# Loading the second half of W2 by index from fp32 in place of a bf16 copy in DRAM, in a fused attention and mixture-of-experts layer

## What was changed

Column chunk 5 of each expert (the second half of W2) is no longer converted. `we_bf` has five chunks in a row, and 60 conversions are spread as four to a head. In the slots, chunk 5 is loaded by index from the fp32 weights `we_t`, with a cast. As `we_t` holds all eight experts, the index is 128 rows higher (`w5ix`), and the bound is that of eight experts. The two experts that are loaded directly are handled as before.

```diff
-DS_OH, DS_ONP, DS_END = 15, 47, 65
+DS_OH, DS_ONP, DS_END = 15, 47, 66
...
-    s_we = nc.dram_tensor("we_bf", [6 * 128, MLP * 2], BF16, kind="Internal").ap()
+    s_we = nc.dram_tensor("we_bf", [6 * 128, 5 * 8192], BF16, kind="Internal").ap()
...
+    w5ix = nc.alloc_sbuf_tensor("w5ix", [128, NSEQ], U32)
...
         v.tensor_tensor(widx.ap(), wi_.ap(), ne_.ap(), ALU.add).then_inc(sem.dve_step, 1)
+        v.scalar_tensor_tensor(w5ix.ap(), wi_.ap(), 128.0, ne_.ap(), ALU.add,
+                               ALU.add).then_inc(sem.dve_step, 1)
...
     def pool_convert(g, j):
 
-        e = CV_ORDER[j // 12]
-        col = (j % 12) * 4096
+        e = CV_ORDER[j // 10]
+        col = (j % 10) * 4096
...
-    def pool_weights(g, n, c, lim_w):
+    def pool_weights(g, n, c, lims):
 
         gr = SEQ_SET[n]
+        lim_w, lim_f = lims
+        if c == 5:
+            g.indirect_dma_start(
+                wbuf(gr, c), None, d_we, bass.IndirectOffsetOnAxis(ap=A(w5ix, n, 1), axis=0),
+                element_offset=c * 8192, bounds_check=lim_f,
+                oob_is_err=False).then_inc(wls[gr][c], 16)
+            return
         g.indirect_dma_start(
             wbuf(gr, c), None, s_we, bass.IndirectOffsetOnAxis(ap=A(widx, n, 1), axis=0),
             element_offset=c * 8192, bounds_check=lim_w,
...
             for j in range(2):
-                pool_convert(g, 5 * h + j)
+                pool_convert(g, 4 * h + j)
             if h % 2 == 0 and h // 2 + 2 < 8:
                 g.wait_ge(sem.pe_blk, NB0 + 10 * h)
                 pool_v(g, h // 2 + 2)
-            for j in range(2, 5):
-                if 5 * h + j < 72:
-                    pool_convert(g, 5 * h + j)
+            for j in range(2, 4):
+                pool_convert(g, 4 * h + j)
...
-        g.wait_ge(sem.cv, 16 * 72)
+        g.wait_ge(sem.cv, 16 * 60)
```

More of the change, by code:

```diff
@@ L878, in dve_lists @@
         v.tensor_tensor(widx.ap(), wi_.ap(), ne_.ap(), ALU.add).then_inc(sem.dve_step, 1)
+        v.scalar_tensor_tensor(w5ix.ap(), wi_.ap(), 128.0, ne_.ap(), ALU.add,
+                               ALU.add).then_inc(sem.dve_step, 1)
         v.wait_ge(sem.pe_disp, 1)
         v.tensor_copy(dp_.ap(), bank(7)[:, 0:5 * NSEQ]).then_inc(sem.dve_step, 1)
-        v.wait_ge(sem.dve_step, 60)
+        v.wait_ge(sem.dve_step, 61)
         v.tensor_tensor(tok.ap(), A(dp_, 0, NSEQ), A(dp_, NSEQ, NSEQ),
@@ L887, in dve_lists @@
                         ALU.add).then_inc(sem.dve_step, 1)
-        v.wait_ge(sem.dve_step, 62)
+        v.wait_ge(sem.dve_step, 63)
         v.tensor_copy(gidx.ap(), tok.ap()).then_inc(sem.dve_step, 1)
@@ L1152, in pool_prog @@
     def pool_prog(g):
-        lim_w, lim_x, lim_y = g.to_reg(6 * 128 - 1), g.to_reg(TL - 1), g.to_reg(TL + 127)
+        lims = (g.to_reg(6 * 128 - 1), g.to_reg(NE * 128 - 1))
+        lim_x, lim_y = g.to_reg(TL - 1), g.to_reg(TL + 127)
         g.memset(ones_sq.ap(), 1.0).then_inc(sem.ones, 1)
@@ L1215, in pool_prog @@
         for c in range(4):
-            pool_next(g, 0, c, lim_w)
+            pool_next(g, 0, c, lims)
         g.wait_ge(sem.pe_xgT, 2)
@@ L1223, in pool_prog @@
         for c in range(2):
-            pool_weights(g, 1, c, lim_w)
+            pool_weights(g, 1, c, lims)
         g.wait_ge(sem.pe_xgT, 4)
@@ L1236, in pool_prog @@
         for c in range(2):
-            pool_next(g, 2, c, lim_w)
+            pool_next(g, 2, c, lims)
         g.wait_ge(sem.pe_h1, 2)
         for c in range(2):
-            pool_weights(g, 3, c, lim_w)
+            pool_weights(g, 3, c, lims)
         pool_scatter(g, 0, lim_y)
         for c in range(2, 4):
-            pool_next(g, 2, c, lim_w)
+            pool_next(g, 2, c, lims)
         g.wait_ge(sem.pe_w2, 4)
         for c in range(4, 6):
-            pool_weights(g, 1, c, lim_w)
+            pool_weights(g, 1, c, lims)
         pool_first(g, 1, 4)
@@ L1256, in pool_prog @@
                 g.wait_ge(sem.pe_h1, n + 1)
-                pool_weights(g, n + 2, 0, lim_w)
-                pool_weights(g, n + 2, 1, lim_w)
+                pool_weights(g, n + 2, 0, lims)
+                pool_weights(g, n + 2, 1, lims)
             pool_scatter(g, n - 1, lim_y)
@@ L1261, in pool_prog, with pool_next @@
                 for c in range(4, 6):
-                    pool_next(g, 2, c, lim_w)
+                    pool_next(g, 2, c, lims)
             if n + 2 < NSEQ:
                 g.wait_ge(sem.pe_h3, n + 1)
-                pool_weights(g, n + 2, 2, lim_w)
-                pool_weights(g, n + 2, 3, lim_w)
+                pool_weights(g, n + 2, 2, lims)
+                pool_weights(g, n + 2, 3, lims)
             if n < NSEQ - 1:
                 g.wait_ge(sem.pe_w2, 4 * n)
-                pool_weights(g, n + 1, 4, lim_w)
-                pool_weights(g, n + 1, 5, lim_w)
+                pool_weights(g, n + 1, 4, lims)
+                pool_weights(g, n + 1, 5, lims)
         pool_scatter(g, NSEQ - 1, lim_y)
-    def pool_next(g, n, c, lim_w):
+    def pool_next(g, n, c, lims):
         g.wait_ge(wls[SEQ_SET[n]][c], 16)
-        pool_weights(g, n, c, lim_w)
+        pool_weights(g, n, c, lims)
     def pool_bias(g, tt):
```

## The program it belongs to

```python
q, k, v = proj(Wq, bq), proj(Wk, bk), proj(Wv, bv)       # per head
q, k = _apply_rotary(q, cos, sin), _apply_rotary(k, cos, sin)
attn = softmax(einsum('bhqd,bhkd->bhqk', q, k) * scale)
out = einsum('bsd,ed->bse', attn @ v, Wo) + bo
x = _layernorm(x + out)
scores = sigmoid(x @ Wg.T) + bias
# the two highest scores of a token choose its experts; their weights are normalised
h1 = einsum('th,efh->tef', x, W1)
h3 = einsum('th,efh->tef', x, W3)
g = silu(h1) * h3 * expert_w[:, :, None]
x = _layernorm(x + einsum('tef,ehf->th', g, W2))
```

## The kernel as it stood

| | |
|---|---|
| time, median of 3 runs | 1862.31 us (1858.39 to 1904.15) |
| profiled execution, its own time | 1853.29 us |
| span of the slowest core (core 1); all cores | 1851.7 us; 1824.1 to 1851.7 us |
| mean granted TensorE clock, core 1 | 0.911 |
| busy: PE, DVE, ACT, POOL | 1508.9, 787.2, 635.6, 336.2 us |
| chain that ended last: PE, DMA | 65%, 19% |
| DMA busy in the 40 slices | 9999999999999999999999977798999699898339 |
| TensorE clock in the 40 slices | 8999999999989999899976997789998998989985 |
| `we_bf` conversions | 72 of 1024 KB (bytes written), 95.7 us from issue to landing |
| weight loads by index | 138 issued (72 `w_a`, 66 `w_b`) |
| HBM read, written | 607.03 MB, 121.63 MB |

### One profiled run, no edit

One profiled execution on the slowest core, in us unless ns is written; L12 is line 12 of the kernel. 1 busy time (PEld: TensorE's weight loads), 2 busy tenths in 40 slices (PEclk: granted clock), 3 DMA queues, 4 the chain that ended last, 5 costly groups with the idle time before them and its releaser, 6 DMA issues.

```text
span 1851.7 us, 24001 instructions; the slowest of 8 cores (1824.1 to 1851.7 us)
## 1 busy us (share of the span) xinstructions
PE 1508.9 (81%) x8305; PEld 784.9 (42%) x8305; DVE 787.2 (43%) x1101; ACT 635.6 (34%) x845; POOL 336.2 (18%) x363
## 2 busy tenths in 40 slices
PE   4799999999989799798843995569995996978950
PEld 2455555555445454455311443224442442434420
DVE  0277777767757577566860446101110110101104
ACT  0156656555545355454640222011110111111114
POOL 4110000000000000010120021334331332333300
PEclk8999999999989999899976997789998998989985
DMA  9999999999999999999999977798999699898339
GB/s 117 181 124 116 117 118 113 123 117 116 119 114 122 117 115 117 115 117 116 116 193 176 207 216 169 152 143 203 264 282 273 160 270 340 251 298 218 66 68 353
DMA packets 73317, 310.75 MB, mean 168 GB/s; under 512 B 19568, under 2 KB 19696, under 8 KB 57456
## 3 DMA queue, kind: packets, MB, share of 16 engines
q0 software_dynamic: 66000, 267.03, 85.6%
q1 hardware_dynamic: 7200, 42.18, 6.5%
HBM read 607.03 MB, written 121.63 MB: 394 GB/s over the span
## 4 chain that ended last, share of the span: by engine, by line
PE 65%; DMA 19%; another core or an unknown queue 5%; issue 4%; DVE 3%; ACT 2%; POOL 1%; ACTq 0%; SPq 0%; DVEq 0%; POOLq 0%
PE pb L277 64%; DMA xg<-x_rows,gidx 7%; DMA y_rows<-ost,sidx 4%; DMA xT<-x_t 3%; DMA wqk<-wqk_t 2%; DMA fy<-y_rows 1%; DVE acc L636 1%; ACT ex L1008 1%; PE pb L495 1%; DMA w_b<-we_bf,widx 1%; DMA w_a<-we_t 1%; DVE mx L598 1%; PE pb L456 0%; POOL xT L1166 0%
## 5 line engine op out<-in xcount | busy, mean ns | idle before, releaser
L277 PE MATMUL pb<-xT,wqk 128*128 128x512 bf16 x1536 | 393.0, 391 | 86.3 <-DMA wqk<-wqk_t 49.5
L1008 ACT ACTIVATE ex<-pb,mq 128x1024 bf16<-128x1024 f32 x256 | 284.4, 1113 | 295.8 <-PE pb L277 286.7
L636 DVE TENSOR_TENSOR acc<-acc,ex 128x1024 f32<-128x1024 f32 x224 | 278.2, 1242 | 111.1 <-ACT ex L1008 108.0
L277 PEld LDWEIGHTS pb<-xT,wqk 128*128 128x128 bf16 x1536 | 152.2, 100 | 274.3 <-issue 109.1
L277 PE MATMUL pb<-wv,xT 128*128 128x256 bf16 x2048 | 257.3, 276 | 1.5 <-ACT vbuf L976 1.3
L277 PEld LDWEIGHTS pb<-wv,xT 128*128 128x128 bf16 x2048 | 201.5, 99 | 59.7 <-issue 5.6
L1103 ACT ACTIVATE ost<-pb,gate 128x512 f32<-128x512 f32 x92 | 62.4, 686 | 351.6 <-PE pb L277 182.9
L277 PE MATMUL pb<-w_a,xgT 128*128 128x512 bf16 x768 | 172.0, 383 | 2.6 <-DMA w_a<-we_bf,widx 2.4
L277 PE MATMUL pb<-w_b,xgT 128*128 128x512 bf16 x704 | 157.9, 383 | 15.7 <-DMA w_b<-we_bf,widx 15.7
L277 PE MATMUL pb<-ex,vbuf 128*128 128x512 bf16 x512 | 154.3, 383 | 9.5 <-ACT ex L1008 9.5
L907 DVE COPY gT<-pb 128x1024 bf16<-128x1024 bf16 x23 | 15.9, 692 | 342.0 <-PE pb L520 302.9
(11 more groups left out here) (155 smaller groups left out, 1401.0 us busy)
## 6 DMA issues: line engine op xcount, KB each, us to landing
we_bf<-we_t POOLq DMA_DIRECT2D x72, 1024.0 KB, 95.7
wqk<-wqk_t POOLq DMA_DIRECT2D x15, 1024.0 KB, 77.9
w_a<-we_t POOLq DMA_DIRECT2D x6, 2048.0 KB
w_b<-we_t POOLq DMA_DIRECT2D x6, 2048.0 KB
xT<-x_t POOLq DMA_DIRECT2D x32, 256.0 KB, 38.3
xT<-wo_t POOLq DMA_DIRECT2D x8, 1024.0 KB, 88.4
ybuf<-x_rows SPq DMA_DIRECT2D x8, 1024.0 KB, 11.5
y_rows<-ybuf SPq DMA_DIRECT2D x8, 1024.0 KB, 10.9
```

The source lines that it names most:

```text
L277: return t.matmul(o, lhsT, rhs, start=first, stop=last, skip_group_check=True)
L636: v.tensor_tensor(acc.ap(), acc.ap(), ex[i % 4].ap(), ALU.add).then_inc(sem.dve_acc, 1)
L1008: s.activation(ex[i % 4].ap(), pb[spair(h, kc)].ap(), AF.Exp, bias=mq[h % 2].ap(), scale=SCALE).then_inc(sem.act_exp, 1)
```

## Timing with the edit

The kernel now needs 3.9% less time.

| | before | after |
|---|---|---|
| time, median | 1863.47 us (4 runs) | 1787.13 us (1786.03 to 1789.76, 4 runs) |
| ratio | 1 | 0.961, 95% interval 0.9587 to 0.9633 |
| span of the slowest core; all cores | 1851.7 us; 1824.1 to 1851.7 | 1786.4 us; 1731.3 to 1786.4 |
| mean granted clock, core 1 | 0.911 | 0.923 |
| start of the output projection, mean of 8 cores | 956.6 us | 894.3 us |

The account below looks back on a forecast made before the run. Until about 1000 us TensorE and the shared GpSimd DMA queue bind in turn, the queue setting the pace from the sixth head; in the expert stage the queue is full again. -95 + 45 = -50 us, from 1862 to 1812 us, range 1782 to 1845.

Parts of the forecast that it names:

- its two terms: Heads and output projection: 95 us gained; expert stage: 45 us lost; sum -50 us.
- That five conversions exceed the pace of a head and four do not: Attention heads: five conversions ask the queue for 58 us a head, four for 49, against TensorE's 50.6.
- The size of the gain: Heads 55 us (49.5 waits for wqk, the rest clock), output projection 40; together 95 us, nearly all on the path.
- The 40 us: Output projection: Wo loads start at their gate and are there when it begins, which gains another 40 us.
- such a recovery of the clock in the heads: Heads: of 55 us gained, what exceeds the 49.5 us of wqk waits is a clock below full during them.
- The loss in the slots: Expert stage: fp32 chunks add 63 us of queue time, gathers and scatters stand behind; 45 us taken as lost.
- The number of loads: Expert stage: six experts are loaded, since the other slots' indices are out of bounds.
- The size of one load: Expert stage: the fifth chunk from fp32 takes 17.8 us against 7.3 in bf16, 10.5 us more for each expert loaded.
- 45 of 63: Expert stage: of 63 us extra queue time, the last load and some gaps hide a part; 45 us are lost.
- The way it could have ended slower: Expert stage: indirect cast loads at half rate, 36 us not 18; six add 172 us, about 1935 us; slower 0.06.

## Looking back

### Why the prediction was right, and where its terms were off

The forecast was 1812 us, in a range of 1782 to 1845, and 1787 were measured: the right way and inside the range, but 5 us from its edge. Each of its two terms was off by 13 us, and both errors made the forecast too slow.

The main cause of the outcome: the DMA queue of the weights was overcommitted in the attention heads, and the change brought its demand below TensorE's pace. With four conversions a head and nothing else of the change the kernel took 1742 us against 1842, a ratio of 0.946. With the fp32 load alone it took 1876 against 1842, a ratio of 1.018. Together they make the measured 0.961.

**That five conversions exceed the pace of a head and four do not: right.** The forecast put the queue's demand at 58 us a head with five and 49 with four, against 50.6 us of TensorE work. On core 1 the eight heads from 399 us on fell from 57.5 to 50.6 us each, TensorE ran at full clock from 200 to 800 us, and the waits for wqk fell from 49.5 to 2.3 us. With three conversions a head the heads stayed at 50.6 us, so the limit does lie between four and five.

**The size of the gain: too small.** The forecast was 55 us in the heads and 40 in the output projection, 95 in all. In the mean of the cores it was 62 and 46, 108 in all. On core 1 the eight heads gave 54.9 us, just the forecast, and what followed them up to the output projection some 4 us more, which the forecast had not counted. The 40 us were read as a wait alone. That wait fell by 36.6 us on core 1 (39.9 to 3.3), and in addition the matmuls of the projection ran quicker, now that the engine paused less between them: a mean of 389 ns in place of 411. In the stage from the projection to the first expert matmul the granted clock rose from 0.77 to 0.85, and the same 811 matmul records took 131.5 in place of 141.8 us of TensorE time. The forecast counted such a recovery of the clock in the heads and left it out here.

**The loss in the slots: right in kind, too large by 13 us.** The forecast was 45 us, out of six loads of 10.5 us extra. The slots became 32 us longer, and it was the transfers behind the new load that made TensorE wait (gathers, 38.8 to 70.6 us). Two numbers in it were wrong, one each way. The number of loads is seven on five of the cores: once the transfers of known size are taken off the 254.45 MB of core 1's GpSimd queue, 88.1 MB are left, 42 chunks of 2.097 MB. The other cores moved 12.58 MB less, which is six chunks, or one expert. The size of one load was the failed step: "the cast's 17.8 us" was taken from the heads, where about three quarters of the bytes are conversions from DRAM to DRAM. Where none of these run beside it, the cast into SBUF is quicker. In full-queue stretches while one gather waited behind a burst of weights, the queue moved, before:

```profile
1636.00:1676.00 40.00, 22.23 (x101) 9.59 (x99) 2.09 (x4) 3.73 (x6) 8.62 (x8) 0.84 1.00 301
```

and after, with the fp32 chunk among them:

```profile
1555.30:1605.20 49.90, 23.16 (x101) 9.86 (x99) 2.05 (x4) 3.73 (x6) 8.61 (x8) 0.76 1.01 257
```

257 GB/s over 49.9 us are 12.8 MB. The 10.7 MB that are not the cast chunk take 35.6 us at 301 GB/s, so the cast chunk took about 14.3 us (an estimate from these two rows), against 7.0 for one in bf16. That is 7.3 us extra, not 10.5. In a kernel with three conversions a head, in a stretch where the queue carried only casts of Wo into SBUF, it moved 158 GB/s, which is 13.3 us for a chunk:

```profile
835.00:850.00 15.00, 9.69 (x43) 3.79 (x41) 14.08 (x19) 8.78 (x10) 4.46 (x6) 1.00 1.10 158
```

The rates lie near one limit on DRAM traffic. Of the 118 GB/s in the heads before the change (200 to 400 us, core 1) 90 were conversions, which read twice what they write to DRAM, and 26 loads into SBUF, which only read: 323 GB/s of reads and writes together. The cast into SBUF at 158 reads 316, and 301 were measured with mostly bf16 loads. The Trainium skill (HBM Reference, Specifications) gives about 358 GB/s of memory bandwidth to each core when both cores of a pair stream. The heads' 323 lies 10% below it. No run here used fewer than eight cores, so that this limit and not another sets the rate is argued, not shown.

Seven loads of 7 us are 49 us of queue time. The stretches of core 1's slots, before and after, bear this out:

```profile
1176.70:1801.70 625.00, 527.25 (x2744) 250.74 (x2744) 72.72 (x114) 88.69 (x139) 197.57 (x184) 0.93 0.82 216
```

```profile
1073.80:1736.30 662.50, 535.73 (x2744) 253.64 (x2744) 72.92 (x114) 88.73 (x139) 197.51 (x184) 0.90 0.85 203
```

By core 1's packet records the busy DMA time rose from 518 to 566 us (the shares of 0.82 and 0.85 are rounded). The slots of this core became 37.5 us longer: TensorE waited 29.3 us more for gathers (21.4 to 50.7), and the same 2744 matmul records took 8.5 us more at a granted clock of 0.90 in place of 0.93. In the mean of the cores 32 us reached the end, two thirds of 49. The forecast let 45 of 63 through, 0.7 of it. That share came near what was measured, but it was a guess without a working behind it. The price of a load was wrong.

**The way it could have ended slower** was an indirect load with a cast at half the rate of a straight one, 36 us for a chunk. At about 14 us it did not happen. (The forecast's sum for it, 1862 less 95 plus 172, is 1939 us and not 1935.)

**What kind of gain it is.** With the twelve conversions moved behind the Wo loads instead of dropped, the kernel took 0.994 of the time before: the heads were as fast, and the first expert matmul came 103.5 us later. So the twelve cost as much there as they had in the heads. The change wins since it takes twelve pieces of 8.9 us off every core and puts back six or seven times 7 us.

### What to carry to other kernels

Where one queue carries bulk traffic and urgent loads, work out its demand for each iteration in microseconds and set it beside the compute engine's. Removing traffic pays until it falls below that pace and nothing after (five to four a head gave 100 us, four to three gave none). Price a transfer from rows that show the same pair of memories and the same traffic beside it: 2 MB of cast cost 17.8 us in a queue of mostly DRAM-to-DRAM conversions, and about 14 into SBUF among bf16 loads. Look for its cost at the small transfers behind it rather than at its own consumer. Compare lengths of stages only among runs of one chip.

### What was not expected of the hardware

A full queue moves fewer bytes of output the more it must read for them: 118 GB/s of mostly DRAM-to-DRAM casts, 158 of casts into SBUF, 257 of a mix with plain bf16, 301 of plain bf16 loads with some gathers and scatters. What runs beside a transfer counts, too. In the heads before the change (200 to 400 us, core 1) the packets of the wqk and wv loads into SBUF moved 8 KB in 1.04 us, and those of the conversions 4 KB in 0.57 us. Over 16 DMA engines that is 126 and 115 GB/s, so the cast into SBUF was not much quicker there.

Transfers of another engine's queue slowed with the weights' queue. With twelve conversions moved into the output projection, SyncE's 1 MB stores landed after 23.4 us in place of 10.9 in the kernel before. The Trainium skill (DMA: Bandwidth & Descriptors, Issuing engines are not separate DMA queues) says that DMAs from different engines run on the same 16 DMA engines and interleave. The doubled landing time agrees.

TensorE's clock recovered as its pauses went, though no instruction of it changed: the granted share between 600 and 800 us rose from 0.94 to 1.00 of the 2.4 GHz level, with the engine busy 175.9 and 199.3 us.
